# Local transformers: a Newton step and the clip on GpSimd, another place for a table load and for the row norm

**Trace summary.** One profiled execution on the slowest core, in us unless ns is written; L12 is line 12 of the kernel. 1 busy time (PEld: TensorE's weight loads), 2 busy tenths in 40 slices (PEclk: granted clock), 3 DMA queues, 4 the chain that ended last, 5 costly groups with the idle time before them and its releaser, 6 DMA issues. The chain is left out here.

```text
span 2901.4 us, 53327 instructions; the slowest of 8 cores (2884.3 to 2901.4 us)
## 1 busy us (share of the span) xinstructions
PE 2179.5 (75%) x18304; PEld 1409.9 (49%) x18304; DVE 2026.0 (70%) x5408; ACT 1717.0 (59%) x3945; POOL 767.8 (26%) x759
## 2 busy tenths in 40 slices
PE   5999948773997423358888888886947488888886
PEld 3555626552554222224444444445735255666665
DVE  4999647764996599857877877773124377777775
ACT  3999637762885122247777777772313266666664
POOL 1000045531000088900000000000010566666662
PEclk7999869996998566679999999998976699999998
DMA  3222020001000012330111111201000211111100
GB/s 109 68 67 67 21 74 20 16 14 55 17 17 15 22 58 73 87 82 24 46 43 27 46 34 36 53 1 59 1 19 2 90 41 33 48 55 48 33 18 14
DMA packets 85141, 119.70 MB, mean 41 GB/s; under 512 B 12813, under 2 KB 62778, under 8 KB 83674
## 3 DMA queue, kind: packets, MB, share of 16 engines
q1 hardware_dynamic: 84618, 115.76, 14.5%
q0 software_dynamic: 256, 0.52, 0.1%
HBM read 78.10 MB, written 24.58 MB: 35 GB/s over the span
## 5 line engine op out<-in xcount | busy, mean ns | idle before, releaser
L589 PE MATMUL l2a_att_ps<-l2a_att_kT,l2a_att_qT 64*128 64x512 f32 (+3 forms) x1536 | 338.2, 521 | 79.8 <-DVE l2a_att_s L729 56.6
L589 PEld LDWEIGHTS l2a_att_ps<-l2a_att_kT,l2a_att_qT 64*128 64x128 f32 x1536 | 126.4, 187 | 206.7 <-DVE l2a_att_s L729 136.0
L729 DVE TENSOR_TENSOR l2a_att_s<-l2a_att_ps,l2a_att_other 128x512 f32<-128x512 f32 (+3 forms) x384 | 202.2, 550 | 25.5 <-ACT l2a_att_other L665 18.5
L734 DVE CUSTOM_DVE_ANT_0 l2a_att_s<-l2a_att_s,mask 128x128 f32<-128x128 f32 (+7 forms) x256 | 194.3, 759 | 34.1 <-issue 0.5
L670 ACT ACTIVATE l2a_att_pT<-l2a_att_ps 128x128 f32<-128x128 f32 (+2 forms) x192 | 94.1, 490 | 180.1 <-PE l2a_att_ps L605 180.1
L665 ACT ACTIVATE l2a_att_other<-l2a_att_ps 128x512 f32<-128x512 f32 (+3 forms) x384 | 176.7, 488 | 35.8 <-PE l2a_att_ps L591 32.9
L654 ACT ACTIVATE l2a_att_s<-l2a_att_s,l2a_att_least 128x128 f32<-128x128 f32 (+7 forms) x256 | 197.4, 771 | 0.0
L558 POOL COPY l2a_att_weight<-l2a_weight 128x16 f32<-128x16 f32 x16 | 3.3, 206 | 647.3 <-PE l2a_att_ps L622 647.1
L734 DVE CUSTOM_DVE_ANT_0 l0a_att_s<-l0a_att_ps,l0a_att_bias 128x1024 f32<-128x1024 f32 x128 | 155.4, 1215 | 11.1 <-DMA l0a_att_bias<-l0a_vec 10.9
L654 ACT ACTIVATE l0a_att_s<-l0a_att_s,l0a_att_least 128x1024 f32<-128x1024 f32 x128 | 148.7, 1162 | 17.1 <-DVE l0a_att_least L734 17.0
L1115 PE MATMUL l3f_layers_ps<-l3f_layers_wqkv,l3f_layers_hT 128*128 128x512 f32 x288 | 148.6, 641 | 13.1 <-DMA l3f_layers_wqkv<-in_L_ffn_Wqkv 13.1
(11 more groups left out here) (512 smaller groups left out, 5935.9 us busy)
## 6 DMA issues: line engine op xcount, KB each, us to landing
l2a_att_qT<-l2a_q SPq DMA_DIRECT2D x32, 512.0 KB
l0a_att_bias<-l0a_vec SPq DMA_DIRECT2D x16, 960.0 KB
l3f_layers_wqkv<-in_L_ffn_Wqkv SPq DMA_DIRECT2D x6, 1536.0 KB, 8.5
l2a_q<-l2a_route_q_stage SPq DMA_DIRECT2D x8, 1024.0 KB, 5.3
l2a_k<-l2a_route_k_stage SPq DMA_DIRECT2D x8, 1024.0 KB, 5.3
l2a_att_kT<-l2a_k SPq DMA_DIRECT2D x16, 512.0 KB
l3f_layers_vm<-l3f_layers_v SPq DMA_DIRECT2D x24, 260.0 KB, 3.2
l2f_w<-in_L_ffn_W SPq DMA_DIRECT2D x2, 2048.0 KB
```

Source lines behind the costliest of these rows:

```text
L589: pe.matmul(banks[:, c, 0:w], qT[b][half, at:at + P], kT[b][half, k0:k0 + w], start=True, stop=False)
L729: dve.tensor_tensor(x[:, k0:k0 + w], banks[:, 0, 0:w], other[:, use % 2, 0:w], ALU.min).then_inc(unit_read, 1)
L734: dve.tensor_tensor_reduce(x, source, add, 1.0, 3.0e38, ALU.add, ALU.min, least[:, n % BUFS, slot:slot + 1]).then_inc(done, 1)
```

**Old kernel.**

| | before |
|---|---|
| median of 3 runs, us | 2910.01 |
| profiled execution's own time, us | 2903.19 |
| its span, us | 2901.4 |
| spans of the 8 cores, us | 2884.3 to 2901.4 |
| busy: PE, DVE, ACT, POOL | 75%, 70%, 59%, 26% |
| granted TensorE clock, mean of each core | 0.883 to 0.889 |

**Computes.**

```python
h = shift_token(x)                       # L3_ffn is computed with the same shift
q, k, v = jnp.split(h @ wqkv, 3, axis=-1)          # then to heads of 64
q = q / jnp.clip(jnp.linalg.norm(q, axis=-1, keepdims=True), 1e-12) * qs
k = k / jnp.clip(jnp.linalg.norm(k, axis=-1, keepdims=True), 1e-12) * ksc
q, k = rotary_xpos(q, k)
x = x + local_attention(q, k, v) @ wo
h = shift_token(x)
mu, var = h.mean(-1, keepdims=True), h.var(-1, keepdims=True)
h = (h - mu) / jnp.sqrt(var + 1e-05) * lg + lb
a, g = jnp.split(h @ w1 + b1, 2, axis=-1)
x = x + (a * jax.nn.gelu(g, approximate=False)) @ w2 + b2
```

**Change tried.** After the Ln and Exp on ScalarE, each inverse root passes through one Newton step on GpSimd, four small operations with a drain between them. The clip of the squared sums goes from VectorE to GpSimd, behind the rotations of k and q. The epsilon of the row variance is added on VectorE. The gelu table is loaded at the start of its slot, with 16 heads ahead of the row shift. With 8 heads the row norm on ScalarE comes ahead of the k copies. GpSimd refines the row's inverse root at the end of its round with 16 heads, and at the start of the next with 8, ahead of the copy of the look-back keys.

```diff
+def newton_apart(pool, v, y, t):
+    pool.tensor_tensor(t, y, y, ALU.mult)
+    pool.drain()
+    pool.tensor_tensor(t, t, v, ALU.mult)
+    pool.drain()
+    pool.tensor_scalar(t, t, -0.5, 1.5, ALU.mult, ALU.add)
+    pool.drain()
+    return pool.tensor_tensor(y, y, t, ALU.mult)
...
 # GpSimd
+            def refine_rows(n):
+                if parts(n)[2]:
+                    pool.wait_ge(rstd_guessed, n)
+                    newton_apart(pool, var[:], rstd[:], rtmp[:]).then_inc(rstd_ready, 1)
...
+                if G == 4:
+                    refine_rows(n - 1)
                 if n > 0:
                     pool.wait_ge(lows, n * heads)
...
                     last.then_inc((q_started, k_started)[i], 1)
+                pool.wait_ge(sq_read, 2 * n + 4)
+                pool.tensor_scalar(ss[:], ss[:], 1e-24, None, ALU.max).then_inc(squared, 1)
                 pool.wait_ge(k_started, n + 2)
                 pool.tensor_tensor(by_head(rot[1]), by_head(rot[1]), by_head(tmp[1]), ALU.add)
+                pool.wait_ge(guessed, n + 2)
+                newton_apart(pool, ss[:], rn[1 - p][:], rt[:]).then_inc(norm_ready, 1)
                 pool.drain()
-                pool.wait_ge(norm_ready, n + 2)
                 pool.tensor_tensor(by_head(rot[1]), by_head(rot[1]), bcast(rn[1 - p][:, 1, :], 2, HD), ALU.mult).then_inc(k_rotated, 1)
+                if G == 8:
+                    refine_rows(n)
...
 # ScalarE
-                    act.preload_act_table_set("gelu_and_others")
                     for c in range(NH):
                         last = act.activation(gate[...], ..., ACT.Gelu, ...)
...
-                    act.activation(rn[(n + 1) % 2][:], logs[:], ACT.Exp, scale=-0.5).then_inc(norm_ready, 1)
+                    act.activation(rn[(n + 1) % 2][:], logs[:], ACT.Exp, scale=-0.5).then_inc(guessed, 1)
...
-                    act.activation(log_var[:], mv[:, 1:2], ACT.Ln, bias=eps[:, 0:1])
+                    act.activation(log_var[:], var[:], ACT.Ln)
                     act.drain()
-                    act.activation(rstd[:], log_var[:], ACT.Exp, scale=-0.5).then_inc(rstd_ready, 1)
+                    act.activation(rstd[:], log_var[:], ACT.Exp, scale=-0.5).then_inc(rstd_guessed, 1)
...
+                    if present(n, "gate") and ("gate", 0) in aux[g]:
+                        act.preload_act_table_set("gelu_and_others")
                     if out and g == at["shift_rows"]:
                         shift_rows()
                     if g == G and present(n, "k"):
                         shift_tokens(n + 2)
-                    for it in body_items(n, g):
-                        copy_out(n, it)
+                    if out and g == at["row_norm"] == G:
+                        for it in body_items(n, g):
+                            if it == ("k", 0):
+                                row_norm()
+                            copy_out(n, it)
...
 # VectorE
-                def clip():
-                    dve.drain()
-                    dve.tensor_scalar(ss[:], ss[:], 1e-24, None, ALU.max).then_inc(squared, 1)
...
-                        dve.bn_aggr(mv[:], stats[:]).then_inc(var_ready, 1)
+                        dve.bn_aggr(mv[:], stats[:])
+                        dve.drain()
+                        dve.tensor_scalar(var[:], mv[:, 1:2], EPS, None, ALU.add).then_inc(var_ready, 1)
```

More of the change, by code:

```diff
@@ L916, in local_transformer_phase @@
         sq = sb("sq", [P, 2, inner])
-        ss, logs, rn = sb("ss", [P, 2, heads]), sb("logs", [P, 2, heads]), [sb(f"rn{i}", [P, 2, heads]) for i in range(2)]
+        ss, logs, rt = (sb(what, [P, 2, heads]) for what in ("ss", "logs", "rt"))
+        rn = [sb(f"rn{i}", [P, 2, heads]) for i in range(2)]
         qT, kT = [sb(f"qT{i}", [P, G, P]) for i in range(2)], [sb(f"kT{i}", [P, G, 3 * HD]) for i in range(2)]
@@ L926, in local_transformer_phase @@
         stats, mv = sb("stats", [P, 6]), sb("mv", [P, 2])
-        log_var, rstd, eps = sb("log_var", [P, 1]), sb("rstd", [P, 1]), sb("eps", [P, 1])
+        var, log_var, rstd, rtmp = (sb(what, [P, 1]) for what in ("var", "log_var", "rstd", "rtmp"))
         gate, u = sb("gate", [P, NH, P]), sb("u", [P, NH, P])
@@ L934, in local_transformer_phase @@
         vm_ready = [sem("vm_ready0"), sem("vm_ready1")]
-        eps_ready, sq_read, squared, norm_ready = sem("eps_ready"), sem("sq_read"), sem("squared"), sem("norm_ready")
+        sq_read, squared, guessed, norm_ready = sem("sq_read"), sem("squared"), sem("guessed"), sem("norm_ready")
         q_started, k_started, q_rotated, k_rotated = (sem(n) for n in ("q_started", "k_started", "q_rotated", "k_rotated"))
@@ L939, in local_transformer_phase @@
         o_ready, entered = sem("o_ready"), sem("entered")
-        fT_ready, var_ready, rstd_ready, hn_ready = sem("fT_ready"), sem("var_ready"), sem("rstd_ready"), sem("hn_ready")
+        fT_ready, var_ready, rstd_guessed, rstd_ready, hn_ready = (sem(what) for what in ("fT_ready", "var_ready", "rstd_guessed", "rstd_ready", "hn_ready"))
         block = ctx.enter_context(nc.Block())
@@ L1089, in _ @@
                     last.then_inc((q_started, k_started)[i], 1)
+                pool.wait_ge(sq_read, 2 * n + 4)
+                pool.tensor_scalar(ss[:], ss[:], 1e-24, None, ALU.max).then_inc(squared, 1)
                 pool.wait_ge(k_started, n + 2)
                 pool.tensor_tensor(by_head(rot[1]), by_head(rot[1]), by_head(tmp[1]), ALU.add)
+                pool.wait_ge(guessed, n + 2)
+                newton_apart(pool, ss[:], rn[1 - p][:], rt[:]).then_inc(norm_ready, 1)
                 pool.drain()
-                pool.wait_ge(norm_ready, n + 2)
                 pool.tensor_tensor(by_head(rot[1]), by_head(rot[1]), bcast(rn[1 - p][:, 1, :], 2, HD), ALU.mult).then_inc(k_rotated, 1)
+                if G == 8:
+                    refine_rows(n)
                 if t == TILES - 2 and l + 1 < depth:
                     layer_tables(l + 1)
+            for n in range(N - 1 - (G == 4), N + 1):
+                refine_rows(n)
         @block.tensor
@@ L1220, in _ @@
             act.wait_ge(zeroed, 1)
-            act.wait_ge(eps_ready, 1)
             def copy_out(n, item):
@@ L1307, in body @@
                         shift_tokens(n + 2)
-                    for it in body_items(n, g):
-                        copy_out(n, it)
+                    if out and g == at["row_norm"] == G:
[3 more added lines that the diff above has]
+                            copy_out(n, it)
+                        if not present(n, "k"):
+                            row_norm()
+                    else:
+                        for it in body_items(n, g):
+                            copy_out(n, it)
                     if prep and g == at["norms"]:
                         norms()
-                    if out and g == at["row_norm"]:
+                    if out and g == at["row_norm"] < G:
                         row_norm()
@@ L1321, in _ @@
         def _(dve):
-            dve.memset(eps[:], EPS).then_inc(eps_ready, 1)
             dve.wait_ge(zeroed, 1)
@@ L1450, in body @@
                         squares(0, "q")
-                        clip()
                     if prep and g == at["q_add"]:
```

**After the run.** Slower: a run takes 4.2% more time than it did.

The changed kernel takes 3028.16 us, the median of 4 runs (3026.32 to 3030.99). The ratio to before is 1.0418, 95% interval 1.0393 to 1.0443: slower, by about 121 us on 2907, the mean of 2903.66 and 2910.01 us.

A forecast was written before the change was run, and what follows sets the result against it. The prediction took ScalarE's program order in the two local transformers as the bound, with its Ln waiting for GpSimd's clip. 2910 + 53 (second transformer) + 16 (first) = 2979 us, stated as 2977, range 2942 to 3003.

The forecast's parts named there:

- the clip's place: Clip on GpSimd behind the rotations of q and k; ScalarE's Ln slips 2.9 us in the second transformer, 1.7 in the first.
- The way from there to the end of the tile: Second transformer: gelu comes 2.2 to 2.3 us later, the gate multiplication waits for it; 24 tiles, 53 us.
- The step that failed first: Second transformer, ScalarE: the early gelu table load could only have hidden in 0.35 us of idle time; no cost added.
- the sum: Whole kernel: 2910 + 53 for the second transformer + 16 for the first = 2979 us, stated as 2977.
- The second failed term: TensorE in the second transformer: times of before taken at a granted clock of 0.98, no slower clock charged.
- The second transformer's Newton steps: Newton steps on GpSimd in the second transformer: no cost charged.
- The first transformer: Ln slips 1.7 us, row norm returns 1 to 1.4, Newton step delays look-back keys 1 us; 16 tiles, 16 us.
- The way to the other side: Both transformers: slack in exps and k copies absorbs the Ln's delay; 0.5 us per tile, 20 us, 2930 us; within 2%: 0.30.

**Why the prediction was wrong in size.**

The forecast was slower, 2977 us with 2942 to 3003 as its range; the kernel took 3028 us. The direction held and the size did not: about 121 us over 2907 instead of 67 over 2910.

The main cause is the clip's place, and this the prediction had. GpSimd clips the squared sums only after it has rotated all of k and q, and ScalarE, which works in order, waits for it before the Ln that begins the inverse roots. That Ln was forecast to come 2.9 us later in the second transformer; the wait ahead of it grew from 1.2 us per tile (27.3 us over 23 tiles) to 4.3 (97.9 over 23). With nothing but the clip moved, the old kernel took 1.0279 of its time, with 26.8 us per tile of the second transformer instead of 24.2 and 16.3 of the first instead of 15.4: 24 x 2.6 + 16 x 0.9 = 77 of the 121 us. With the clip alone put back, the changed kernel fell from 1.0418 to 1.0163.

The way from there to the end of the tile was partly wrong. The prediction let the multiplication by the gate wait for ScalarE's gelu, which it took to come 2.2 us later. In the body that it read, VectorE's copy of the last turned probabilities ended 0.1 us after the gelu, and with the clip alone moved the copy decides: the gelu had ended at 2653.97 us, the copy started at 2654.55, after a wait for TensorE, and the multiplication followed it.

The step that failed first: that the early gelu table could only hide in 0.35 us of idle time, and so cost nothing. The load's 1.28 us now stand ahead of ScalarE's copy of the shifted rows, and TensorE's program has the turn of these rows ahead of the feed-forward's value matmuls and of the last turn of the probabilities. So the load delays that same copy on VectorE and, behind it, the multiplication by the gate: from the start of the Ln to that of the multiplication it took 6.8 us before, 6.7 with the clip late and the load where it was, and 8.2 with both changed. With the load alone put back the second transformer fell from 28.7 to 27.0 us per tile and the kernel by 33 us, which the sum did not have.

The second failed term is TensorE's clock. The sum took the times of before, at a granted clock of 0.98 in the second transformer, as given; with the change the clock is 0.85. After a stretch in which TensorE was busy for 1.32 of 5.60 us its granted clock was 0.50, and six value matmuls took 1.49 us instead of 0.83. Per tile the same matmuls take 2.1 us more; with the clip alone moved, at a clock of 0.90, it is 1.5 us more (442.68 / 540 x 26.8 = 22.0 us instead of 20.5). That may be why the clip alone cost 2.6 us per tile where the idle times gave 2.2. No run here changed the clock without changing the waits, so its share of the 121 us is worked out from these traces and not shown by itself, and it overlaps with the shares of the clip and of the load.

The second transformer's Newton steps were given no cost in the sum. In the full change that is nearly right: without them it takes 28.3 us per tile instead of 28.7 on the core read, and 0.2 us less in the mean of the 8 cores. It is so only in the company of the late clip. With clip and table load both put back and the steps kept, the kernel took 1.0269 of before, 2.9 us more per tile. The steps had pushed GpSimd's 1.9 us multiplication of k onto VectorE's addition of q's two parts, which took 2.07 us in the median and up to 2.95 instead of a median of 1.21; in the full change it took 1.22 us at most in 24 bodies. With all steps kept and the multiplication put ahead of them, the kernel took 0.9993. The Trainium skill, SBUF — State Buffer, under "SBUF: two separate sides", describes such a lock: a VectorE operation with two SBUF inputs and a GpSimd operation that reads SBUF exclude each other for a whole instruction. The traces agree: 2.72 us for the addition, ending 1.1 us after the multiplication that began before it.

What a part costs depends on what stands beside it. In the second transformer the clip brings 24.2 us per tile to 26.8, the Newton steps on top 27.0, the early load on top of both 28.7. But with the clip back on VectorE the Newton steps alone give 27.1, and the early load on top of them 26.4: there it helps, by 0.7 us per tile. That fits the collision, since the addition was then over 1.5 us long in 6 of 23 bodies instead of 21; why it met the multiplication less often was not tested.

The first transformer was forecast at 1 us more per tile and gave 1.3, but not from the parts forecast. The sum let the earlier row norm cancel most of the Ln's delay and charged 1 us for the Newton step ahead of the look-back keys. The clip alone added 0.9 us, and its return took 2.0 off the full change. Both Newton steps together cost 1.0 us on the core read (16.7 us per tile with them, 15.7 without) and 0.6 in the mean of the 8 cores; the step of the row alone was not measured. With clip and table load back the transformer took 14.7 us against 15.4 before. That is a gain, which fits the row norm ahead of the k copies, but no run had this move alone. So the nearness of 1 and 1.3 is in part luck.

The way to the other side, that single bodies hide slack and only 20 us stay, did not come.

**What to carry to other kernels.**

Before a small operation moves to an idle engine, see where in that engine's program it lands and who waits for its result: 0.28 us of clip became 3 us more of waiting because it stood behind the rotations. When an operation on one engine moves, follow the orders of the other engines as well, since the first new wait may appear on an engine that the move does not name, here TensorE with the shifted rows. And a delay of an operation on GpSimd can put it onto one of VectorE's that it had missed until then, so look at what each neighbour does at the new time, not only at whether the engine is free. Last, try a move beside the others it ships with: the early table load cost 33 us with the clip late and saved about 20 with the clip in its old place.

**What the runs showed of the hardware.**

- An addition on VectorE (128x1024, both inputs and the output in SBUF) and a multiplication on GpSimd on tiles of the same size don't overlap: the addition took 1.21 us alone and 2.72 us when it began 0.26 us after the multiplication. A GpSimd operation on 128x1, 0.19 us elsewhere, took 1.17 us beside that addition.
- GpSimd's small operations hardly depend on their size here: 0.19 us for one column, 0.22 to 0.26 us for 32, and with the drains a chain of four starts one every 0.33 to 0.42 us. A Newton step is thus 1.2 to 1.6 us, the two chains together some 2.7 us per tile.
- TensorE's mean granted clock fell where it got new waits of 1 to 3 us within a body. Over the same 540 us of the second transformer it was 0.98 before, 0.85 with the full change (waits of 2.44 and 1.93 us in the body shown), 0.90 with the clip alone moved, 0.87 with the collision (waits of 1.3 us in the mean for the addition) and 0.96 with the collision gone.
